# A gated cross-attention and FP4 feed-forward kernel: five queues in a new order, and the ffn weight quantised in slices

### What does this kernel compute?

```python
# x, ctx: [32, 128, 512] float32
q = _layernorm(x)
Q, K, V = q @ Wq.T + bq, ctx @ Wk.T + bk, ctx @ Wv.T + bv     # each [32, 128, 16 heads, 32]
score = einsum('bshd,bsgd->bshg', Q, K)      # heads against heads, within one token
attn = einsum('bshg,bsgd->bshd', softmax(score), V)
x = x + tanh(g_xattn) * (attn @ Wo.T + bo)
# feed-forward with both operands quantised to FP4 in blocks of 16, with FP8 block scales
wq, ws, w_scale = quantize_nvfp4(ffn_weight)                  # [512, 512], scale from its largest value
xq, xs, _ = quantize_nvfp4(_layernorm(x), x_scale)
x = x + tanh(g_ffn) * ((xq * xs) @ (wq * ws).T * x_scale * w_scale + ffn_bias)

def quantize_nvfp4(x, s):
    block_amax = abs(x in blocks of 16).max()
    bs_q = (block_amax / (6 * s)) rounded to float8_e4m3, at most 448
    xq = round_e2m1(x / (bs_q * s))          # to 0, 0.5, 1, 1.5, 2, 3, 4, 6
```

### Which lines change?

A new order in every queue, and the weight in four slices.

Every `step(i)` is laid out anew. feed_forward moves behind the o projection, dequantised_T into the next step, heads_T, high_o, block_max and block_scales to the end of the step before, residual2 to one step later, and inputs are loaded and split one step earlier. The ffn weight is multiplied, rounded, clamped, dequantised and transposed in four slices of 512 columns. The low part of half the key weight moves from GpSimd to VectorE, and weights are loaded by halves in turn.

```diff
+            load_half(1, 1, wraw[0], WqT)
             load_c(0)
-            load_w(0, wraw[1], WkT)
+            load_half(0, 1, wraw[1], WkT)
+            load_half(2, 0, wraw[2], WvT)
             load_x(0)
-            load_r(0)
+            load_c(1)
+            load_r(1)
             sp.dma_start(bkA[:, :], bk).then_inc(bqk_in, 16)
             sp.dma_start(bqA[:, :], bq).then_inc(bqk_in, 16)
-            load_w(2, wraw[2], WvT)
+            load_half(2, 1, wraw[2], WvT)
             load_rows(bvB, bv, bv_in)
-            load_c(1)
             load_x(1)
-            load_r(1)
             sp.wait_ge(w_lo[0], 2)
-            load_w(4, wraw[1], Wf)
-            sp.wait_ge(w_lo[1], 2)
-            load_w(3, wraw[0], WoT)
-            load_rows(gbo, bo, gbo_in)
-            load_r(2)
-            spread_K(0)
+            load_half(4, 0, wraw[1], Wf)
+            load_half(4, 1, wraw[1], Wf)
             load_c(2)
             load_x(2)
+            sp.wait_ge(w_lo[1], 2)
+            load_half(3, 0, wraw[0], WoT)
+            load_half(3, 1, wraw[0], WoT)
+            spread_K(0)
             load_rows(gbf, bf, gbf_in)
+            load_rows(gbo, bo, gbo_in)
+            load_c(3)
+            load_x(3)
 
             def step(i):
                 if valid(i):
                     send_v(i)
-                if valid(i + 3):
-                    load_x(i + 3)
-                    load_c(i + 3)
-                if valid(i):
                     fetch_v(i)
+                if valid(i - 4):
+                    store(i - 4)
+                if valid(i + 2):
+                    load_r(i + 2)
+                if valid(i):
                     spread_P(i)
                 if valid(i + 1):
                     spread_K(i + 1)
-                if valid(i + 3):
-                    load_r(i + 3)
-                if valid(i - 3):
-                    store(i - 3)
-
-            for i in range(NT + 3):
+                if valid(i + 4):
+                    load_c(i + 4)
+                    load_x(i + 4)
+
+            for i in range(NT + 4):
                 step(i)
             for slot in range(RING):
                 sp.wait_ge(stored[slot], 16 * len(range(slot, NT, RING)))
...
+                                   per_block(wblk[:, 7, NB * a:NB * a + NB]), ALU.mult).then_inc(wy_ok, 1)
 
             def step(i):
-                if valid(i - 2):
-                    residual2(i - 2)
-                    block_scales(i - 2)
+                if valid(i):
+                    normalise_P(i)
+                if valid(i - 3):
+                    residual2(i - 3)
+                if valid(i + 1):
+                    bias_K(i + 1)
+                if i == 0:
+                    weight_over_scale(0)
+                if valid(i + 2):
+                    low_x(i + 2)
+                if i == 0:
+                    weight_over_scale(1)
+                if i == 1:
+                    weight_over_scale(3)
                 if valid(i - 3):
                     output(i - 3)
-                if valid(i):
-                    normalise_P(i)
-                if valid(i + 2):
-                    low_ctx(i + 2)
-                if valid(i + 1):
-                    bias_K(i + 1)
-                if valid(i + 2):
-                    low_x(i + 2)
                 if valid(i + 1):
                     bias_Q(i + 1)
                 if valid(i):
                     residual(i)
-                if i == 0:
-                    weight_over_scale()
-
-            pool.memset(KBD[:, :, :], 0.0).then_inc(bd_zero, 1)
+                if valid(i - 1):
+                    block_scales(i - 1)
+                if valid(i + 3):
+                    low_ctx(i + 3)
+                if i == 0:
+                    weight_over_scale(2)
+
             pool.memset(PBD[:, :, :], 0.0).then_inc(bd_zero, 1)
             low_ctx(0)
-            low_wk(0)
+            pool.memset(KBD[:, :, :], 0.0).then_inc(bd_zero, 1)
             low_x(0)
+            low_ctx(1)
             bias_K(0)
-            low_ctx(1)
             bias_Q(0)
+            low_ctx(2)
             low_x(1)
             for i in range(NT + 3):
                 step(i)
...
@@ -484,73 +489,93 @@
                     act.wait_ge(out_ok, t)
                 act.activation(fs[:, :], b_dF[:, :], ACT.Copy, scale=oscale[:, :]).then_inc(fs_ok, 1)
 
-            def weight_steps():
-                act.wait_ge(wy_ok, 1)
-                act.activation(wraw[2][:, :, :], wraw[0][:, :, :], ACT.Abs, scale=A4).then_inc(wc_ok, 1)
-
-            def weight_clamp():
-                act.wait_ge(wr_ok, 2)
-                act.activation(wraw[2][:, :, :], wraw[0][:, :, :], ACT.Relu, bias=F4_MAX).then_inc(wcl_ok, 1)
-                act.wait_ge(wcl_ok, 1)
-                act.activation(wraw[2][:, :, :], wraw[2][:, :, :], ACT.Relu, bias=2 * F4_MAX, scale=-1.0).then_inc(wcl_ok, 1)
-
-            def weight_f(part):
-                act.wait_ge(wf_mm, part + 1)
-                act.activation(WfT[:, 2 * part:2 * part + 2, :].rearrange("p a n -> p (a n)"),
-                               b_dF[:, :].bitcast(BF16), ACT.Copy).then_inc(wf_ok, 1)
+            def weight_steps(a):
+                act.wait_ge(wy_ok, a + 1)
+                if a == 0:
+                    act.wait_ge(w_lo[2], 2)
+                act.activation(wraw[2][:, a, :], wraw[1][:, a, :], ACT.Abs, scale=A4).then_inc(wc_ok, 1)
+
+            def weight_clamp(a):
+                act.wait_ge(wr_ok, a + 1)
+                act.activation(wraw[2][:, a, :], wraw[1][:, a, :], ACT.Relu, bias=F4_MAX).then_inc(wlow_ok, 1)
+                act.wait_ge(wlow_ok, a + 1)
+                act.activation(wraw[2][:, a, :], wraw[2][:, a, :], ACT.Relu, bias=2 * F4_MAX, scale=-1.0).then_inc(wcl_ok, 1)
+
+            def weight_f(half):
+                act.wait_ge(wf_mm, 2 * half + 2)
+                act.activation(WfT[:, :, 2 * P * half:2 * P * half + 2 * P].rearrange("p k (b n) -> p b k n", b=2),
+                               b_dF[:, :].bitcast(BF16).rearrange("p (b k n) -> p b k n", b=2, k=KC), ACT.Copy).then_inc(wf_ok, 1)
+
+            def gates():
+                act.wait_ge(small_in, 16 * 3)
+                act.activation(tg[:, :], g2[:, :], ACT.Tanh).then_inc(set_act, 1)
+                act.preload_act_table_set("natural_log_exp_and_others")
 
             def step(i):
+                if valid(i):
+                    exponential(i)
+                if i == 0:
+                    high_w(3, 0, wraw[0])
+                if valid(i + 1):
+                    mask(i + 1)
+                if i == 0:
+                    high_w(3, 1, wraw[0])
+                if i == 1:
+                    weight_steps(2)
+                if i == 2:
+                    weight_f(0)
                 if valid(i + 1):
                     newton1(i + 1)
-                if i == 0:
-                    high_w(3, 0, wraw[0])
-                    high_w(3, 1, wraw[0])
+                if valid(i - 3):
+                    dequantised_T(i - 3)
+                if valid(i - 2):
+                    steps_of_y(i - 2)
+                if valid(i + 1):
+                    normalise1(i + 1)
+                if i == 0:
+                    weight_steps(0)
+                if i == 1:
+                    weight_steps(3)
+                if valid(i - 2):
+                    clamp(i - 2)
+                if i == 2:
+                    weight_f(1)
                 if valid(i - 3):
                     scale_F(i - 3)
-                if valid(i):
-                    exponential(i)
-                if valid(i - 2):
-                    steps_of_y(i - 2)
-                if valid(i - 1):
-                    high_o(i - 1)
-                if valid(i + 1):
-                    mask(i + 1)
-                if valid(i + 2):
-                    high_ctx(i + 2)
-                    high_x(i + 2)
-                if i == 1:
-                    weight_steps()
-                if i == 2:
-                    weight_f(0)
-                if valid(i + 1):
-                    normalise1(i + 1)
-                if valid(i - 2):
-                    clamp(i - 2)
-                if i == 1:
-                    weight_clamp()
-                if i == 2:
-                    weight_f(1)
                 if valid(i - 1):
                     normalise2(i - 1)
-                if valid(i - 2):
-                    dequantised_T(i - 2)
-
+                if i == 1:
+                    weight_clamp(2)
+                if valid(i + 3):
+                    high_ctx(i + 3)
+                    high_x(i + 3)
+                if i == 0:
+                    weight_steps(1)
+                if valid(i):
+                    high_o(i)
+                if i == 0:
+                    weight_clamp(0)
+                    weight_clamp(1)
+                if i == 1:
+                    weight_clamp(3)
+
+            act.preload_act_table_set("natural_log_exp_and_others")
+            high_w(0, 0, wraw[1])
```

(223 more changed lines are left out.)

65 lines of the change are left out of this document (27 added, 38 removed).

### What does the profiler show before the change?

The page is one execution under the profiler, slowest core; times in us unless marked ns, Lnnn a source line. Parts: engine busy times, 40 slices in busy tenths (PEclk is TensorE's granted clock), DMA queues, the critical chain, the costliest instruction groups (busy, mean ns, idle before and its releaser), DMA issues.

```text
span 584.2 us, 11567 instructions
## 1 busy us (share of the span) xinstructions
PE 503.6 (86%) x4006; PEld 382.4 (65%) x4006; DVE 446.1 (76%) x774; ACT 346.1 (59%) x848; POOL 382.4 (65%) x429
## 2 busy tenths in 40 slices
PE   5778479999999999999999999999999999998541
PEld 1557367777777777777777777777777777775320
DVE  3896858787888888788887788888888878788442
ACT  4724546666666666666666666666666666664432
POOL 6438346677777777776767777777777777776322
PEclk9897889999999999999999999999999999999775
DMA  7943423555544445555555554444555555433100
GB/s 280 316 108 108 108 55 83 136 146 145 145 135 133 117 117 121 136 136 136 136 141 146 145 142 130 129 117 112 132 136 136 136 136 145 110 91 90 37 18 36
DMA packets 104025, 73.92 MB, mean 127 GB/s; under 512 B 73632, under 2 KB 73632, under 8 KB 103968
## 3 DMA queue, kind: packets, MB, share of 16 engines
q1 hardware_dynamic: 103536, 73.18, 47.0%
q10 hardware_dynamic: 432, 0.00, 0.0%
HBM read 39.60 MB, written 16.78 MB: 96 GB/s over the span
## 4 chain that ended last, share of the span: by engine, by line
DVE 39%; ACT 20%; POOL 17%; issue 15%; PE 7%; DMA 1%; POOLq 0%; ACTq 0%; DVEq 0%
POOL R L311 7%; DVE ln L575 6%; DVE QA L610 5%; DVE KA L604 5%; ACT bank L458 4%; DVE R L647 4%; DVE bank L661 4%; ACT oTh L447 3%; DVE bank L665 3%; DVE PT L631 2%; POOL blk L318 2%; POOL blk L328 2%; DVE ln L577 2%; PE bank L819 2%; DVE blk L659 2%
## 5 line engine op out<-in xcount | busy, mean ns | idle before, releaser
L311 POOL TENSOR_TENSOR R<-R,gbf 128x512 f32<-128x512 f32 x32 | 40.4, 1263 | 110.9 <-ACT bank L458 110.9
L407 ACT ACTIVATE ln<-ln 128x1 f32<-128x1 f32 x64 | 12.6, 196 | 86.9 <-DVE ln L579 86.9
L919 PE MATMUL bank<-WfT,xdT 128*128 128x512 bf16 x128 | 35.7, 405 | 30.7 <-ACT xdT L479 30.7
L819 PE MATMUL bank<-WTh_k,cTh 128*128 128x512 f32 x128 | 58.0, 453 | 4.3 <-DVE WTl_k L570 4.3
L819 PE MATMUL bank<-WTh_o,oTh 128*128 128x512 f32 x128 | 51.3, 401 | 7.5 <-DVE oTl L641 7.5
L298 POOL TENSOR_TENSOR probs<-probs,srec 128x512 f32<-128x512 f32 x32 | 33.6, 1050 | 34.1 <-DVE srec L625 34.1
L819 PE MATMUL bank<-WTh_q,xTh 128*128 128x512 f32 x128 | 54.0, 422 | 0.0
L820 PE MATMUL bank<-WTl_k,cTh 128*128 128x512 f32 x128 | 52.1, 407 | 0.0
L819 PE MATMUL bank<-WTh_v,cTh 128*128 128x512 f32 x128 | 50.7, 396 | 1.6 <-DVE WTl_v L570 1.6
L821 PE MATMUL bank<-WTh_k,cTl 128*128 128x512 f32 x128 | 52.1, 407 | 0.0
L820 PE MATMUL bank<-WTl_q,xTh 128*128 128x512 f32 x128 | 51.3, 400 | 0.0
(11 more groups left out here) (132 smaller groups left out, 1455.3 us busy)
## 6 DMA issues: line engine op xcount, KB each, us to landing
cin<-in_ctx SPq DMA_DIRECT2D x32, 256.0 KB, 4.7
xin<-in_x_T SPq DMA_DIRECT2D x32, 256.0 KB, 4.4
R<-in_x SPq DMA_DIRECT2D x32, 256.0 KB, 3.2
KBD<-KA SPq DMA_DIRECT2D x128, 64.0 KB, 2.0
v_scratch<-vN SPq DMA_DIRECT2D x32, 256.0 KB, 3.2
VV<-v_scratch SPq DMA_DIRECT2D x32, 256.0 KB, 3.8
PBD<-PT SPq DMA_DIRECT2D x128, 64.0 KB, 2.0
out<-R SPq DMA_DIRECT2D x32, 256.0 KB, 3.3
```

Source lines behind the costliest of these rows:

```text
L311: pool.tensor_tensor(R[:, t % RING, :], R[:, t % RING, :], gbf[:, :], ALU.add).then_inc(x1b_ok, 1)
L819: pe.matmul(bank[:, :], h_, WTh[i][:, k, :], start=(k == 0), stop=False)
L919: last = pe.matmul(b_dF[:, :], xdT[:, P * k:P * k + P], WfT[:, k, :], start=(k == 0), stop=(k == KC - 1))
```

### How fast was the old version?

| | before |
|---|---|
| median of 3 runs | 587.64 us |
| the profiled execution: time, span | 586.04 us, 584.2 us |
| busy over the span: PE, DVE, ACT, POOL | 503.6, 446.1, 346.1, 382.4 us |
| busy in the 100 us from 200 to 300: PE, DVE, ACT, POOL | 93.58, 81.34, 65.35, 70.83 us |
| granted TensorE clock, 100 to 540 us | 1.00 |
| mean of VectorE's attended R, norm statistics, block max, block multiply (L647, L575, L654, L661) | 751, 668, 691, 699 ns |
| mean of VectorE's transposes KA, QA, PT, oN (L604, L610, L631, L637) | 1090, 1098, 666, 717 ns |
| mean of VectorE's smax, probs, ssum, oTl (L614, L618, L623, L641) | 680, 691, 674, 691 ns |
| mean of VectorE's add and subtract steps, xdq, vN (L665, L670, L677, L598) | 664, 696, 772, 678 ns |
| ScalarE's normalise2, from its first small operation to its end (311.44 to 314.33) | 2.89 us |

### What was predicted before the run?

The prediction took a ring of waits, not any engine's sum, to bound the steady rounds. 587.6 - 24 (rounds) - 5 - 3 (head) + 1 (key weight, load order) - 1 (end) = 555.6, say 555 us, range 547 to 568.

### Did it help?

The kernel now needs 7.3% less time.

With the change the kernel takes 544.22 us (median of 4 runs, 543.38 to 544.53) against 587.25 us (585.76 to 587.82): ratio 0.9269, 95% interval 0.9248 to 0.9290. The profiled run took 544.53 us, span 542.7 us.

What follows compares the result with a forecast made beforehand.

Steps and rivals of the forecast that it cites:

- A ring of waits sets the pace, not an engine's sum: Steady rounds: attended residual, norm, block maximum, scale and next attended set the 15.85 us round; VectorE is only 81% busy.
- Rounds of 14.95 to 15.1 us: Steady rounds: the new VectorE and ScalarE queue takes about 14.5 us, just under TensorE's own 14.95 us.
- 30 rounds at 0.8 us give back 24 us: From attended of tile 1 to that of tile 31: 30 rounds, each 0.8 us shorter, 24 us less.
- Which part shortens the ring: Steady rounds: late feed_forward, its operand copied later, residual2 (1.26 us) off the block scales, heads_T and block_max earlier break it.
- The head gives back 7 us: Start to attended of tile 1: 5 us less from slices, 3 less behind them, perhaps 1 us more cost.
- The loss ahead of the first scores: Head: VectorE's extra share of the key weight and the new load order may cost 1 us.
- The end loses residual2, 1 us: End of the kernel: the last tile's chain no longer holds residual2, 1 us less.

### Why was the prediction wrong?

The main cause of the gain is that the norm and the FP4 chain no longer set the round. Before, a ring of waits (attended residual, norm, residual2, block scales, VectorE's queue to the next attended) took 15.85 us while TensorE had 14.95 us of work. Now TensorE's own work sets the round, at 14.97 us, and is 82% of the chain of waits, as against 7%. What shows it: in the kernel before, moving residual2 and feed_forward later in their queues, and setting transpose_o, oTh, the exponential, low_o and exp_sum ahead of the FP4 chain, with the load order and the whole weight left as they were, gave 551.7 us and rounds of 14.94 us. That is 35 of the 43 us. Four kernels with different orders on GpSimd, ScalarE and VectorE (this one, the kernel after, the kernel after with residual2 put back, and the kernel after with the slices put together) took 418.1 to 418.4 us for 28 rounds, which fits one limit that they share, TensorE's work.

The time came out below the predicted range, 544.2 us against 547 to 568. Step by step:

- *A ring of waits sets the pace, not an engine's sum.* Right. The chain of waits before had TensorE at 7%, and it was not TensorE's wait for xdT that mattered: with feed_forward alone moved late the kernel took 587.0 us, and the pause appeared ahead of project_o.
- *Rounds of 14.95 to 15.1 us.* Right, 14.97 us measured. The Trainium skill, "Perfetto Trace Analysis", section "Optimization Strategies", says to optimize the engines that block the critical path when the matmul engine is idle; the traces agree, with the addition that here no operation on that path was made shorter, only the order was changed.
- *30 rounds at 0.8 us give back 24 us.* This is the step that failed, in two ways. The 28 full rounds gave 0.91 us each, 25.4 us where 22.4 had been put down: 0.8 stands for a round of 15.05 us, inside the expected range, and the round came out near its lower end. And the two last rounds are not like the others: TensorE has only the V projection of the last tile in the first of them and none of K, Q and V in the second, so its 14.95 us is no bound there. Before they still took 15.7 and 15.9 us, with TensorE busy for only 18.3 of the 30 us from 531 to 561, and idle for 4.39 us ahead of one project_o; after they take 12.3 and 13.0 us. That gave 6.3 us where 1.6 had been put down. Together the 30 rounds gave 31.7 us.
- *Which part shortens the ring* (feed_forward late, residual2 away from the block scales, heads_T and block_max a step earlier). Right in part. The prediction gave one ring and put residual2's 1.26 us and the place of feed_forward into it side by side. There were two. Moving residual2 alone gave 578.9 us and not the 560 us that one ring would allow, as a second ring over xdT, feed_forward, project_K, transpose_o and oTh took 15.73 us. Both moves gave 567.4 us and rounds of 15.21 us; the rest of the round needed moves that the prediction does not name, above all low_o and exp_sum, which stood in VectorE's queue behind a wait of 0.8 us. Moving heads_T and block_max was not needed: the kernel of 551.7 us has them in their old places.
- *The head gives back 7 us* (5 in the quantisation, 3 behind it, 1 lost). 9.2 us measured, mis-sized by 2. From the scores of tile 0 to those of tile 2 it went from 39.4 to 35.3 us (68.03 - 32.76), 4 us; from there to attended of tile 1 from 15.5 to 10.2 us, 5 us. The loss ahead of the first scores was 0.3 us and not 1. With the slices put together again the head was 4.7 us longer. The Trainium skill says of such cases ("Perfetto Trace Analysis", "Optimizing Scalar/DVE Operations") that "breaking up instructions may allow work to be completed sooner"; the run agrees. Part of the gain is TensorE's clock: before, TensorE waited 8.27 us for the dequantised weight, was busy for 2.51 of the 10 us from 60 to 70, and its granted clock was 0.79 in the 10 us behind that; after it was busy for 7.69 of them and the clock stayed at 1.00. How many microseconds that is was not measured.
- *The end loses residual2, 1 us.* 0.6 us measured from attended of the last tile to the end: 21.1 us in every trace in which residual2 does not stand ahead of the block scales, 21.7 to 21.8 us in every one in which it does.

In sum the span fell by 41.5 us where 32 had been predicted: 31.7 from the rounds (24 predicted), 9.2 from the head (7), 0.6 from the end (1). The 7.7 us missing in the rounds and the 2.2 us missing in the head put the time below the range, the rounds first of all.

Why the two last rounds shortened so much can be read from the chains of waits. Before, the chain goes from the block scales by the block multiply to oTh and oTl, and by them to project_o and the next attended, so that each of these rounds holds the norm, the scales and project_o one after the other:

```profile
538.79 0.40 POOL blk L328
...
540.83 0.60 ACT oTh L447
...
542.20 0.80 PE bank L819
```

After, oTh and oTl stand ahead of the wait for the scales, and the chain comes from the softmax by the DMA that spreads the probabilities:

```profile
509.23 1.98 DMA PBD<-PT
...
514.72 0.61 ACT oTh L452
...
516.10 0.79 PE bank L881
```

The runs agree: the two rounds took 31.5 us with residual2 and feed_forward late, where oTh still stood behind the scales, and 25.2 us once it stood ahead of them. The 6.3 us also hold a clock: TensorE ran in part at the lower level in these rounds before (0.72 from 551 to 561 us) and after (0.50 from 512 to 522 us), and two other kernels with the order of after took 23.0 and 23.7 us for them in their profiles.

What stays open: of the 4.5 us of the head that are not the slices, 3.3 came with the new order alone (551.7 us kernel, attended of tile 1 at 84.13 instead of 87.39 us); how the rest divides among the load order, the earlier inputs and the other moves was not tried. Which of the reordered calls (transpose_o, high_o, exponential, low_o, exp_sum) shortens the round by the last 0.3 us was not tried one by one either.

### What carries over to other kernels?

Where every engine has a pause in each round, look for the ring that returns to the same operation one round later, and then for the next ring close behind it: here a move that gave 1.4% and one that gave nothing gave 3.4% together. In each in-order queue, put operations that need nothing of the slow chain ahead of the first one that waits for it. Price the rounds in which the future bound is absent (here the last two) by their own chain of waits, not by the distance to that bound; and split one-time work into pieces that fit between the operations of the first rounds.

### What did the runs show of the hardware?

Of one operation of VectorE (xdq, the dequantised values) and one of GpSimd that overlap, the one that starts second took longer. The mean of xdq was 772 ns before and is 1674 ns after, that of the query's bias on GpSimd was 1294 ns and is 1733 ns, with the same shapes. The timeline after:

```profile
303.34 1.29 POOL L332 TENSOR_TENSOR R<-fs,R 128x512 f32<-128x512 f32 x1 [2.39 <-ACT fs L490]
303.50 1.67 DVE L712 SCALAR_TENSOR_TENSOR xdq<-cl,blk 128x512 bf16<-128x512 f32 x1
304.59 1.73 POOL L288 TENSOR_TENSOR QA<-QA,bqA 128x512 f32<-128x512 f32 x1
305.10 0.68 DVE L612 BATCH_NORM_STATS2 ln<-R 128x6 f32<-128x512 f32 x1
```

In the kernel built from the one before by the new order of the queues alone (551.7 us), xdq came 0.04 us ahead of GpSimd's operation and kept its 0.69 us, and GpSimd's took 1.79 us:

```profile
309.66 0.69 DVE L678 SCALAR_TENSOR_TENSOR xdq<-cl,blk 128x512 bf16<-128x512 f32 x1
309.70 1.79 POOL L305 TENSOR_TENSOR R<-R,gbo 128x512 f32<-128x512 f32 x1
```

In both the times are as if the second to start did nearly all its work after the first has ended: xdq ends 0.54 us behind GpSimd's output (305.17 against 304.63), and its shortest time is 0.69; GpSimd's QA and R end 1.15 us behind xdq and usually take 1.29. The statistics of R, with one input, ran beside GpSimd in 0.68 us (mean before 0.67). The Trainium skill, "GPSIMD Engine Reference", section "Specifications", says that GpSimd's SBUF interfaces contend with VectorE's instructions with two SBUF inputs; xdq is such a one (cl and blk), and the trace agrees. Here the 0.9 us a round do not lengthen the round, which is TensorE's 14.97 us; over 32 tiles (mean 1559 ns after, 774 before) they add some 25 us to VectorE's busy time, which rose by 20 in all, so that the rise need not be more work done.

The granted TensorE clock in the last tiles differed between profiles in which the operations before it were alike. In the windows after, the stretch around the last project_o has 0.50 of full speed (the lower of the levels of 1.2 and 2.4 GHz), and TensorE's passes start 0.43 us apart there (0.23 at full clock):

```profile
512.00:522.00 10.00, 8.31 (x38) 5.48 (x31) 4.84 (x8) 4.25 (x9) 4.31 (x8) 0.50 0.08 28
```

In the kernel after with its four slices put together again, which differs from it in the head alone, the windows of the profiled run had 1.00 in the like stretch. It took 547.1 us, while its three other runs took 550.5 to 551.4:

```profile
515.00:525.00 10.00, 5.96 (x56) 3.94 (x56) 6.15 (x12) 5.37 (x15) 5.70 (x8) 1.00 0.11 35
```

So the two last rounds of that profile (23.0 us) are not to be set beside the 25.3 us of the kernel after. The pauses ahead of the stretch are in both: 2.89 us in which TensorE waits for the spread probabilities of the last tile, with TensorE busy for 4.63 us of the 8 us from 504 after and for 4.75 us of the 8 us from 509 here. Why the clock fell in one and not in the other stays open.
